# Other places for the logit units, task pieces, transposes and the copy of the output sums in an attention step

## What was changed

The logit units stand at other places (units 1, 2, 4, 5 and 7 one place later); the exponentials on ScalarE go by the same table. The copy of the output sums on ScalarE moves from place 10 to 9. The second pieces of Q0 and V0 move from place 3 to 5, the transposes AT0 and AT1 from places 10 and 12 to 5 and 7, ahead of K1, which moves from 7 and 8 to 8 and 9, and X0 and X1 move from 7 and 9 to 5 and 8. The places at which ScalarE and VectorE empty a task follow the place of its last piece. No operation is added or taken away.

```diff
 TASK_PLACES = (
-    (("OT", (1,)), ("Q0", (2, 3)), ("K0", (7, 9))),
-    (("OT", (1,)), ("Q1", (2, 3)), ("K1", (7, 8)), ("AT0", (10,)), ("AT1", (12,))),
-    (("OT", (1,)), ("V0", (2, 3)), ("V1", (7, 8)), ("WO0", (9, 11))),
-    (("OT", (1,)), ("WO1", (2, 3)), ("X0", (7,)), ("X1", (9,))),
+    (("OT", (1,)), ("Q0", (2, 5)), ("K0", (7, 9))),
+    (("OT", (1,)), ("Q1", (2, 3)), ("AT0", (5,)), ("AT1", (7,)), ("K1", (8, 9))),
+    (("OT", (1,)), ("V0", (2, 5)), ("V1", (7, 8)), ("WO0", (9, 11))),
+    (("OT", (1,)), ("WO1", (2, 3)), ("X0", (5,)), ("X1", (8,))),
 )
 PLACES = 14
-LOGIT_AT = (4, 5, 6, 8, 9, 10, 12, 13, 15, 16)
+LOGIT_AT = (4, 6, 7, 8, 10, 11, 12, 14, 15, 16)
 PV_AT = {6: (0, 1, 2, 3)}
-EVAC_O_AT = 10
+EVAC_O_AT = 9
```

## What the kernel has to compute

```python
# x: (16, 512, 256); 16 heads of 16; 8 experts, top 2, hidden size 256
def attn(x):                       # on the layer-normed x
    Q, K, V = (einsum('bsd,hkd->bhsk', x, W) for W in (WQ, WK, WV))
    scores = einsum('bhqd,bhkd->bhqk', Q, K) / sqrt(16)
    scores = where(causal, scores, -inf)
    probs = softmax(scores, axis=-1)
    attn = einsum('bhqk,bhkv->bhqv', probs, V)
    return einsum('bhsv,hdv->bsd', attn, WO)

x = x + attn(layernorm(x))
x = x + moe_ffn(layernorm(x))      # routed experts and a shared one: not touched by the change
```

## The kernel as it stood

| what | before |
|---|---|
| median of 3 runs | 1535.38 us (1535.04 to 1536.76) |
| profiled execution: its own time, span | 1531.74 us, 1530.0 us |
| TensorE matmul busy | 1339.4 us (88%) |
| VectorE busy | 995.6 us (65%) |
| ScalarE busy | 755.4 us (49%) |
| GpSimd busy | 612.5 us (40%) |

### Profiler output for the unedited kernel

The page is one execution under the profiler, slowest core; times in us unless marked ns, Lnnn a source line. Parts: engine busy times, 40 slices in busy tenths (PEclk is TensorE's granted clock), DMA queues, the critical chain, the costliest instruction groups (busy, mean ns, idle before and its releaser), DMA issues. The chain is left out here.

```text
span 1530.0 us, 30402 instructions
## 1 busy us (share of the span) xinstructions
PE 1339.4 (88%) x9298; PEld 902.8 (59%) x9298; DVE 995.6 (65%) x2781; ACT 755.4 (49%) x1577; POOL 612.5 (40%) x758
## 2 busy tenths in 40 slices
PE   3689999999999999999999679997729999999997
PEld 3345556655555556556554354554418887877875
DVE  6797887778777877787778467676634443443432
ACT  2356665665556555666566352121105555555543
POOL 1123322333233323332232221677754555555555
PEclk9799999999999999999999899999869999999999
DMA  9211221122112111221111021465434666665655
GB/s 276 66 59 57 69 66 63 64 67 67 64 60 69 63 62 65 67 67 63 62 65 44 31 74 37 159 221 179 155 132 75 104 96 96 101 99 93 98 87 74
DMA packets 134866, 134.60 MB, mean 88 GB/s; under 512 B 24128, under 2 KB 128320, under 8 KB 134720
## 3 DMA queue, kind: packets, MB, share of 16 engines
q1 hardware_dynamic: 108608, 96.96, 20.3%
q0 software_dynamic: 26112, 35.81, 13.9%
HBM read 34.49 MB, written 47.33 MB: 53 GB/s over the span
## 5 line engine op out<-in xcount | busy, mean ns | idle before, releaser
L418 ACT ACTIVATE PR<-logit 128x512 f32<-128x512 f32 x640 | 368.0, 607 | 321.7 <-PE logit L566 321.2
L671 DVE CUSTOM_DVE_ANT_0 score<-score,causal 128x384 f32<-128x384 f32 (+1 forms) x512 | 314.0, 638 | 127.9 <-PE score L542 125.9
L351 POOL TENSOR_SCALAR_AFFINE_SELECT PR<-PR 128x640 f32<-128x640 f32 (+2 forms) x384 | 173.0, 482 | 440.5 <-ACT PR L418 440.5
L542 PE MATMUL score<-KS,QS 96*128 96x128 bf16 (+3 forms) x1024 | 273.8, 307 | 12.9 <-DMA KS<-part 7.4
L566 PE MATMUL logit<-QS,KS 98*128 98x256 bf16 (+3 forms) x1024 | 241.8, 302 | 48.8 <-DMA QS<-nm 20.4
L1588 POOL DMA_INDIRECT out<-e_y,e_rows x136 | 211.7, 1557 | 177.0 <-issue 93.6
L1488 PE MATMUL e_pu<-ew_hi,e_xT 128*128 x544 | 194.5, 398 | 0.0
L1573 DVE TENSOR_TENSOR e_h<-e_gate,e_pu 128x256 f32<-128x256 f32 x136 | 57.3, 421 | 204.6 <-ACT e_gate L1558 197.2
L566 PEld LDWEIGHTS logit<-QS,KS 98*128 98x128 bf16 x1024 | 86.5, 98 | 142.4 <-ACT PR L418 81.6
L579 PE MATMUL opsum<-PR,V_sb 128*17 128x512 f32 (+3 forms) x2048 | 154.0, 442 | 2.0 <-issue 2.0
L542 PEld LDWEIGHTS score<-KS,QS 96*128 96x128 bf16 x1024 | 100.4, 98 | 84.5 <-issue 37.2
(11 more groups left out here) (161 smaller groups left out, 2313.7 us busy)
## 6 DMA issues: line engine op xcount, KB each, us to landing
QS<-part SPq DMA_DIRECT2D x384, 64.0 KB, 2.6
KS<-part SPq DMA_DIRECT2D x384, 64.0 KB, 2.6
e_rows<-sorted_rows SPq DMA_DIRECT2D x136, 129.0 KB, 2.5
out<-sums SPq DMA_DIRECT2D x16, 512.0 KB, 3.2
x_sb<-x SPq DMA_DIRECT2D x3, 2048.0 KB, 18.6
x_sb<-ew SPq DMA_DIRECT2D x12, 512.0 KB, 5.2
out<-e_y,e_rows POOLq DMA_INDIRECT x136, 3.9
x_sb<-x SPq DMA_DIRECT2D x4, 512.0 KB, 5.4
```

The lines of the kernel that those rows point to most:

```text
L351: pool.affine_select(out=v, in_=v, compare_op=ALU.is_ge, fill=0.0, base=0, pattern=([[0, v.shape[1]]] if k < 2 else []) + [[1, P]], channe ...
L418: act.activation(PR[:, g % 2, k // 5, k % 5, :], logit[:, n % 2, :], ACT.Exp).then_inc(logit_free, 1)
L542: mm = pe.matmul(out, QS[0:ROWS1, h, qt * P:(qt + 1) * P], KS[0:ROWS1, h, 0:cols], start=True, stop=by_add)
L671: dve.tensor_tensor_reduce(out=score[:, n % 3, 0:cols], in0=score[:, n % 3, 0:cols], in1=causal[:, S - cols:S], scale=1.0, scalar=2 * MASK ...
```

## Expected

The prediction took TensorE to pace the attention's steps, so that only waits could change. Gains of 13 and 29 us less losses of 13 and 8 us saved 21 us: 1514 us, 8 times in 10 between 1497 and 1538.

## Timing with the edit

Run time stayed within half a per cent, down by 0.44%.

| | before | after |
|---|---|---|
| median | 1535.21 us (16 runs, 1531.29 to 1539.06) | 1528.12 us (16 runs, 1521.94 to 1533.62) |
| ratio after / before | | 0.9956 (95% interval 0.9942 to 0.9969) |
| span of the profiled execution | 1530.0 us | 1526.8 us |
| start of the last output projections of the attention (L522) | 868.84 us | 861.33 us |

The change makes the kernel faster by 0.44%, about 7 us, a third of the 21 us that I forecast. The attention ends 7.5 us earlier in the trace. The rest of the span is the same code and took 661.2 us before and 665.5 after; in the traces of all nine kernels it took 659.9 to 674.0 us, one trace each, and whether these 4 us come with the change is not shown.

A forecast was written before the change was run, and what follows sets the result against it.

The forecast's parts named there:

- TensorE paces the steps, and the change can only win or lose waits: In the attention, TensorE is busy 47.20 of a batch's 49.76 us and loses the rest in waits for ScalarE and VectorE.
- The wait of the second transpose goes, 13 us: AT1 at place 7, right after the products with V, finds its bank free: 0.81 us idleness, some 13 us over 16 batches.
- About 0.45 us a step of waits for exponentials goes, 29 us: Logit units spread around the products with V: about 0.45 of 1.2 us a step saved, 29 us over 64 steps.
- Unit 6 waits 0.2 us more a step, 13 us, behind the copy of the output sums: Logit unit 6, at place 12, waits for an exponential following that copy: 0.47 us before, 0.2 us a step more, 13 us lost.
- The first logit unit comes 0.65 us earlier in the steps of Q0 and V0 and waits 0.25 us in each, 8 us: In those steps it comes one piece earlier, before the maxima's second transfer lands: about 0.25 us wait, 8 us over 32 steps.
- The sum: All terms over the attention: 13 + 29 - 13 - 8 = 21 us saved, giving 1514 us.

## Looking back

### Why the direction was right and the size three times too big

Steps are named by their task (X, Q0, Q1, V0); their lengths are read between the turns, TensorE's transposes of the maxima (L551), one in each step, and a batch is the sum of its four steps (medians over twelve batches). Waits in us a batch are what the gaps between matmul starts exceed the matmuls' own time by, mean of the same batches. K1 is the second projection of the keys, in two pieces in Q1's step; the row of a step is the line of the table that places its pieces.

**The main cause of the gain.** The kernel got faster, 1535.21 to 1528.12 us (ratio 0.9956), because the logit units were spread around the products with V. With nothing but the new logit places and the copy of the output sums at place 9 the kernel took 1518.76 us against 1532.86 (ratio 0.9886, 0.9857 to 0.9914). Before, unit 2 stood at the third of three places in a row with a logit unit, in a ring of two banks; between it and the score unit ahead lie 0.46 us in the timeline, where such a score unit of 384 columns takes 0.165:

```profile
631.00 0.33 PE L542 MATMUL score<-KS,QS 96*128 96x384 bf16 x1
631.46 0.39 PE L566 MATMUL logit<-QS,KS 98*128 98x256 bf16 x2
```

After, unit 2 stands behind the products with V, and nothing is lost between it and the score unit of 512 columns (0.22 us):

```profile
630.94 0.39 PE L542 MATMUL score<-KS,QS 96*128 96x512 bf16 x1
631.16 0.38 PE L566 MATMUL logit<-QS,KS 98*128 98x256 bf16 x2
```

That is 0.30 us in each of the four steps, 1.18 us a batch; unit 8's wait, 0.57 us a batch before, is gone as well, after and with the logit places and the copy alone.

**The main cause of the shortfall.** The transposes of the attention were moved ahead of K1, and that row costs more than it saves. With it undone, and all else of the change kept, the kernel took 1519.81 us against 1533.73 (ratio 0.9906, where the whole change has 0.9956), and a batch 48.53 instead of 49.17 us. With the logit places and the copy moved, the wait that the row removes was already down from 0.81 to 0.22 us of idleness. In exchange K1 ends a place later: VectorE splits it (takes the low part out of its bank) after the last score maximum, the negated maxima are ready 1.89 instead of 0.90 us after the turn, and the step of V0 takes 13.34 us instead of 12.40. Putting K1 back a place but leaving the transposes ahead of it left the batch at 49.16 us: the maxima were ready 1.28 us after the turn, but the copies of AT1, K1 and the output sums then ran in a row on ScalarE, and a logit unit stood idle for 1.07 us instead of 0.47. At one place VectorE is late, at the other ScalarE.

The prediction's steps, one by one:

- *TensorE paces the steps, and the change can only win or lose waits*: right. A batch went from 49.77 to 49.17 us with the same instructions, and it is waits that went: those named below sum to 4.8 us a batch before and 4.1 after, 0.7 less, as is the mean batch (50.34 to 49.67).
- *The wait of the second transpose goes, 13 us*: the wait went (1.02 us a batch of TensorE's time), but this is the term that failed. I priced the transposes' move and put the move of K1, which the same row makes, at nothing. At the old logit places the row alone wins 0.47 us a batch; with the new ones it loses 0.64, some 10 us over 16 batches where 13 us of gain were forecast.
- *About 0.45 us a step of waits for exponentials goes, 29 us*: right. Units 2 and 8 gave 1.75 us a batch, 0.44 a step.
- *Unit 6 waits 0.2 us more a step, 13 us, behind the copy of the output sums*: mechanism right in part, size too small. The 0.47 us that I showed as this wait in the kernel before was unit 7's. The waits of units 6 and 7 went from 1.40 to 2.79 us a batch, 0.35 a step; with the new logit places and the copy alone they were 2.31, 0.23 a step, so the size was about right for these and the rest came with the task pieces. With the copy left at place 10 and no piece moved unit 6 waited 1.46 us a batch instead of 2.14, but the kernel was slower than with the copy at 9 (1523.82 against 1518.76 us), because the copy then stood right ahead of the exponential of unit 5, for which unit 7 waits: that wait rose from 0.17 to 0.77 us a batch.
- *The first logit unit comes 0.65 us earlier in the steps of Q0 and V0 and waits 0.25 us in each, 8 us*: wrong in cause. In undisturbed batches that wait went from nothing to 0.72 us in V0's step, for the later maxima there, and to 0.05 in the step of Q0, where the piece moved in the same way. With the row of Q1's step undone it was 0.04 in Q0's step and nothing in V0's, with both pieces still moved. (The mean over the batches, late transfers included, went from 0.59 to 1.29 us a batch.) With V0's piece put back to place 3 the step of V0 still took 13.05 us, as a score unit then waited for VectorE.
- *The sum*: gains of 2.8 us a batch where 42 us over 16 batches, 2.6, were forecast; losses of 2.1 where 1.3 were. The difference, 0.7 us a batch over 16 batches, is 11 us; 7.1 us were timed. Of the missing part the trace shows one piece: in the second batch the granted clock fell in the trace after and not in that of before (last section), and the batch took 56.04 instead of 52.57 us. This does not set the runs above apart: it fell there with the row of Q1's step undone too.

That waits cannot be taken one by one is what the runs that missed their expectation teach: with units 4 and 5 a place earlier than in the change, unit 6's waits fell from 2.45 to 0.69 us a batch and yet the kernel took 1538.12 us, as TensorE came earlier to a turn for which VectorE was not ready (waits of 1.82 us a batch there, 0.26 after). In the step of X VectorE is busy for 11.06 of 12.02 us after (windows by step; columns are the stretch, its length, then busy us of TensorE, its weight loads, VectorE, ScalarE and GpSimd), and this step is 11.98 to 12.02 us long in all nine kernels:

```profile
599.50:611.52 12.02, 10.92 (x95) 6.84 (x93) 11.06 (x31) 7.13 (x14) 2.75 (x7) 1.00 0.20 67
611.52:623.08 11.56, 10.95 (x89) 6.33 (x90) 9.06 (x26) 6.95 (x13) 3.50 (x8) 1.00 0.21 70
623.08:635.42 12.34, 11.86 (x99) 7.36 (x97) 9.62 (x26) 8.92 (x18) 5.08 (x9) 1.00 0.20 66
635.42:648.76 13.34, 12.77 (x111) 9.06 (x109) 9.50 (x27) 8.32 (x16) 4.09 (x8) 1.00 0.19 61
```

VectorE works in program order in these rows: in the batch of these windows the turn ran at 635.42 us for 0.27 us, but VectorE began the negated maxima at 636.73, 1.0 us after it, behind K1's split and a part of the norm. The Trainium skill, "TensorE: Matmul & The Clock Gate", section "Architectural detail: the array is 16× 32×32, not 1× 128×128", states this of ScalarE and VectorE: both are strictly first in, first out, while TensorE can pull weight loads ahead of matmuls in flight. The trace agrees for VectorE in these rows.

What stays open: the task pieces of X (places 5 and 8) and the earlier piece of Q0 were not tried alone. The step of X shows no effect of its pieces; VectorE is busy in it for 10.9 to 11.2 us in all nine kernels, so that VectorE bounds it is likely, but not shown by a run.

### What to carry to other kernels

When a piece of work moves to another place, follow what its result triggers on each in-order engine behind it: the copy, the split, and what stands behind these in the same program. Price every row that the diff changes, also the piece that only makes room (here K1): at neither of the two places tried for it behind the transposes did the row pay. And where engines pace each other through short rings, try the parts of a change singly: here one part alone gave 14 us by the medians (17 by its ratio), and all parts together 7.

### What the runs showed of the hardware

The granted clock fell to its lower level (1.2 GHz) for some 10 us early in the attention in the trace after and not in that of before. Windows of 108 to 113 and 113 to 118 us, first before, then after (the eighth number, behind the five busy times, is the granted clock):

```profile
108.00:113.00 5.00, 4.08 (x32) 3.03 (x32) 4.68 (x17) 4.07 (x7) 0.18 (x1) 1.00 0.05 15
113.00:118.00 5.00, 4.05 (x42) 1.56 (x41) 3.28 (x12) 3.50 (x7) 2.51 (x4) 1.00 0.32 107
```
```profile
108.00:113.00 5.00, 3.46 (x27) 2.62 (x24) 4.64 (x16) 3.04 (x5) 0.00 (x0) 0.56 0.01 2
113.00:118.00 5.00, 5.00 (x15) 2.69 (x13) 1.91 (x7) 1.45 (x3) 1.35 (x3) 0.50 0.22 72
```

Just before, in the trace after, TensorE had stood idle for 0.90 and 1.00 us within 2 us, waiting for ScalarE and VectorE (in the trace before, 0.35 and 0.84 us around the same turn). The other traces show that the fall goes with the logit places: between 113 and 118 us the granted clock was 0.50 to 0.69 in all seven kernels whose logit units had moved and 1.00 in the two with the old places, and the second batch took 53.4 to 56.0 us against 52.6 (before) and 51.0 (the row of Q1's step alone). These are one trace of each kernel, and what in the places does it is open.

The transfer of the negated maxima, 4 KB, lands 1.7 us after its issue in the median, but in some steps of every kernel TensorE waited longer for it; of the 48 steps of the twelve batches 3 to 8 were over 0.3 us longer than the median of their kind. One such wait in the trace of the kernel with V0's second piece put back (timeline, TensorE), in a step whose like in the previous batch shows none:

```profile
671.41 0.38 PE L566 MATMUL logit<-QS,KS 98*128 98x512 bf16 x1 [1.34 <-DMA QS<-nm]
```

What delays it is open. After the two longest such waits, 2.41 us with units 4 and 5 a place earlier and 1.90 us with Q1's row undone, the granted clock fell as well (0.78 from 441 to 446 us in the one, 0.66 from 485 to 490 in the other), and these steps were 3.5 and 3.6 us longer than their kind. The Trainium skill, "DMA: Bandwidth & Descriptors", section "Anatomy of one DMA — SWDGE (gpsimd) path", gives a transfer a fixed cost of about 2 us whatever its size, on GpSimd's path. These are issued by SyncE, and the trace has 1.7 us for them, somewhat less.
